# Cross-attention and a routed FFN on one core: the first routing reordered, dummy products resized, one weight load moved

## The diff under test

- VectorE: the statistics of tile 13 go from ahead of the first slots to behind the ids; the two comparisons of `experts_of` become one; several small steps (`logits`, `shares`, `held_of`, `first_values`, one `w_rest`, the normalisation of tile 13) go to later places.
- TensorE: the gate turns of tiles 12 and 13 go behind the first ids, and their logits later by as much; the dummies ahead of the ids are 28 instead of 30, 18 new ones stand between the two halves of the ids, those behind are 6 instead of 16, and those ahead of the first gathered tile's turn 4 instead of 10; `first_weights` goes from expert step 1 to 2.
- ScalarE copies the gate's turn of tile 12 behind the sigmoids and that of tile 13 behind the first gathered tile. GpSimd's `rstd` of tile 13 goes behind the first two gathers.
- The last raw weight load is issued at expert step 1 instead of at the end of attention.

```diff
-        WARM, WARM_IDS, WARM_OUT, WARM_X0 = 30, 30, 16, 10
+        WARM, WARM_IDS, WARM_HALF, WARM_OUT, WARM_X0 = 30, 28, 18, 6, 4
 # SP
             load_w(4 * E9 - 2)
-            load_w(4 * E9 - 1)
...
+                if n == 1:
+                    load_w(4 * E9 - 1)
 # TensorE: project
                     if i == NT - 1 and c == G_AT:
-                        gate_turn(NT - 3)
+                        gate_logits(NT + 1 - LAG_G)
 # first_ids
                 for q in range(2 * K1):
+                    if q == K1:
+                        warm(WARM_HALF, WARM_LATE)
                     pe.wait_ge(v1_ok, q // K1 + 1)
 # drain
                 prob_turn(NT - 1)
-                gate_turn(NT + 1 - LAG_G)
                 pe.wait_ge(sub_ok, 3 * NT)
                 warm(WARM_IDS, WARM_LATE)
                 first_ids()
-                gate_logits(NT + 1 - LAG_G)
+                gate_turn(NT + 1 - LAG_G)
                 warm(WARM_OUT, WARM_LATE)
                 project(NT - 1)
-                gate_logits(NT - 3)
+                gate_turn(NT - 3)
 # expert steps
-                if s in (1, 2):
+                if s in (0, 1, 2):
                     gate_logits(NT - 3 + s)
...
-                if s == 1:
+                if s == 2:
                     first_weights()
-                if s == 2:
                     pe.wait_ge(lg_ok, NT)
 # ScalarE
             p_high(NT - 1)
-            gate_copy(NT + 1 - LAG_G)
             sigmoids(0, K1)
             act.activation(mx[:, 0, 0:1], eps[:], ACT.Silu)
+            gate_copy(NT + 1 - LAG_G)
+            first_high()
             gate_copy(NT - 3)
-            first_high()
 # VectorE: experts_of
-                for k in range(2):
-                    ins = dve.tensor_tensor(oh[:, k], by_expert(con[:, C_IOTA:C_IOTA + E9], n),
-                                            idx[:, k].unsqueeze(2).to_broadcast([P, n, E9]), ALU.is_equal)
-                link(ins)
+                link(dve.tensor_tensor(oh, by_expert(con[:, C_IOTA:C_IOTA + E9], n).unsqueeze(1).to_broadcast([P, 2, n, E9]),
+                                       idx.unsqueeze(3).to_broadcast([P, 2, n, E9]), ALU.is_equal))
 # drain
                 p_low(NT - 2)
-                stats(NT - 3)
-                aggregate(NT - 3)
                 first_slots()
-                logits(NT - LAG_G)
                 first_rows()
                 residual(NT - 2)
+                logits(NT - LAG_G)
                 first_index()
                 p_low(NT - 1)
                 ids_of(0)
-                normalise2(NT - 3)
-                logits(NT + 1 - LAG_G)
+                stats(NT - 3)
+                aggregate(NT - 3)
                 stats(NT - 2)
                 aggregate(NT - 2)
+                logits(NT + 1 - LAG_G)
                 w_rest(4 * EARLY + 3)
-                w_rest(4 * E9 - 4)
+                normalise2(NT - 3)
                 first_low()
-                logits(NT - 3)
 # fstep
+                if n == 0:
+                    w_rest(4 * E9 - 4)
+                    hidden(0)
...
+                if n == 1:
+                    logits(NT - 2)
+                    shares(0)
...
                 if n == -1:
...
+                    logits(NT - 3)
                 if n == 0:
                     normalise2(NT - 1)
-                    shares(0)
-                if n == 1:
-                    held_of(0)
...
-                if onf(n, 0):
+                if onf(n, 0) and n > 0:
                     hidden(n)
-                if n == 0:
+                if n == 1:
                     first_values()
-                    logits(NT - 2)
+                    held_of(0)
                     pick(NT - LAG_G)
-                if n == 1:
                     pick(NT + 1 - LAG_G)
 # GpSimd
-                if on(n, LAG_X1):
+                if on(n, LAG_X1) and n < NT:
                     rstd(n - LAG_X1)
...
                 if n == -1:
+                    rstd(NT - 3)
                     rstd(NT - 2)
```

## The computation

```python
x = x + xattn(layernorm(x), ctx, ctx, mask, Wq, Wk, Wv, Wo, bo)
h = layernorm(x).reshape(-1, 256)
scores = sigmoid(h @ gate.T + bias)                  # 9 experts
top, sel = top_k(scores, 2);  top = top / (top.sum(-1) + 1e-20)
cw = einsum('tk,tke->te', top, one_hot(sel, 9))
out = 0
for e in range(9):
    out += cw[:, e:e+1] * ((silu(h @ w1[e].T) * (h @ w3[e].T)) @ w2[e].T)
x = x + out
```

## Baseline

| what | value |
|---|---|
| time, median of 3 runs | 422.72 us (421.77 to 423.09) |
| the profiled execution: time, span | 424.6 us, 422.8 us |
| busy, share of the span: PE, DVE, ACT, POOL | 96%, 65%, 60%, 60% |
| mean granted clock of TensorE | 0.984 |
| granted clock 170 to 176, 176 to 182, 182 to 188 us | 1.00, 0.88, 0.83 |
| granted clock 188 to 194, 194 to 200, 200 to 206 us | 1.00, 0.72, 1.00 |
| busy share of the DMA engines 176 to 182, 182 to 188, 188 to 194 us | 0.08, 0.64, 0.81 |

### Profiler output for the unedited kernel

One profiled execution on the slowest core, in us unless ns is written; L12 is line 12 of the kernel. 1 busy time (PEld: TensorE's weight loads), 2 busy tenths in 40 slices (PEclk: granted clock), 3 DMA queues, 4 the chain that ended last, 5 costly groups with the idle time before them and its releaser, 6 DMA issues.

```text
span 422.8 us, 10092 instructions
## 1 busy us (share of the span) xinstructions
PE 403.8 (96%) x3150; PEld 304.1 (72%) x3150; DVE 275.9 (65%) x670; ACT 253.5 (60%) x444; POOL 253.1 (60%) x214
## 2 busy tenths in 40 slices
PE   8999999999999999798999999999999999999991
PEld 7767676777777777675777777777777777777771
DVE  1777968999999989976988854444444444444430
ACT  3759889999999996613655444444444444444430
POOL 6536789999999998262245544445444544444242
PEclk9999999999999999988999999999999999999996
DMA  7993286777676687154998968899887998887763
GB/s 220 328 347 122 73 215 189 201 207 221 185 215 185 195 231 211 51 172 92 155 130 142 149 120 125 153 139 141 141 141 141 138 133 151 144 143 142 116 69 36
DMA packets 113584, 67.73 MB, mean 160 GB/s; under 512 B 88064, under 2 KB 106880, under 8 KB 113536
## 3 DMA queue, kind: packets, MB, share of 16 engines
q1 hardware_dynamic: 105856, 56.60, 58.0%
q0 software_dynamic: 7680, 10.49, 16.5%
HBM read 36.23 MB, written 9.96 MB: 109 GB/s over the span
## 4 chain that ended last, share of the span: by engine, by line
PE 54%; issue 16%; DMA 13%; DVE 6%; POOL 5%; POOLq 3%; ACT 2%; SPq 1%; DVEq 0%; ACTq 0%
PE ps L845 15%; PE ps L675 11%; PE ps L645 10%; DMA out_rows<-work,idx_all 10%; PE ps L865 7%; PE ps L658 3%; POOL work L1739 3%; POOLq L1748 3%; DMA w_all<-in_wv 2%; PE ps L641 2%; PE ps L582 2%; PE ps L547 1%; PE ps L690 1%; DVE work L1220 1%; DMA w_all<-in_wk 1%
## 5 line engine op out<-in xcount | busy, mean ns | idle before, releaser
L845 PE MATMUL ps<-w_all,work 128*128 x960 | 151.4, 314 | 2.4 <-issue 1.9
L845 PEld LDWEIGHTS ps<-w_all,work 128*128 128x128 f16 x960 | 93.9, 98 | 49.4 <-issue 2.7
L1760 POOL DMA_INDIRECT out_rows<-work,idx_all x40 | 64.1, 1602 | 102.0 <-ACT work L1108 94.6
L1548 DVE SCALAR_TENSOR_TENSOR work<-ps,work 128x352 f32<-128x352 f32 x80 | 41.2, 523 | 66.3 <-PE ps L845 66.2
L865 PE MATMUL ps<-w_all,work 128*128 x681 | 80.8, 273 | 0.0
L865 PEld LDWEIGHTS ps<-w_all,work 128*128 128x128 f16 x681 | 66.2, 98 | 10.9 <-issue 0.2
L1673 POOL TENSOR_TENSOR w_all<-stage,w_all 128x1088 f16<-128x1088 f32 x31 | 70.1, 2261 | 5.5 <-ACT w_all L947 5.5
L1087 ACT ACTIVATE work<-ps 128x352 f32<-128x352 f32 x80 | 36.8, 463 | 53.6 <-PE ps L845 53.6
L1093 ACT ACTIVATE work<-work 128x704 f16<-128x704 f32 x39 | 30.8, 790 | 61.3 <-DVE work L1548 61.3
L1739 POOL DMA_INDIRECT work<-xn_rows,idx_all x40 | 41.1, 1026 | 32.1 <-DVE work L1541 10.5
L645 PE MATMUL ps<-w_all 128*128 128x462 f16 (+1 forms) x288 | 57.4, 336 | 0.0
(11 more groups left out here) (162 smaller groups left out, 534.1 us busy)
## 6 DMA issues: line engine op xcount, KB each, us to landing
stage<-in_wt SPq DMA_DIRECT2D x36, 544.0 KB, 4.2
work<-in_x SPq DMA_DIRECT2D x30, 128.0 KB, 2.4
out_rows<-work SPq DMA_DIRECT2D x18, 128.0 KB, 2.4
xn_rows<-work SPq DMA_DIRECT2D x18, 128.0 KB, 2.6
w_all<-in_x SPq DMA_DIRECT2D x1, 1536.0 KB, 14.6
work<-work SPq DMA_TRANSPOSE x78, 3.6
w_all<-in_wq SPq DMA_DIRECT2D x4, 256.0 KB, 6.6
w_all<-in_wv SPq DMA_DIRECT2D x2, 512.0 KB, 8.2
```

The costliest lines, as they stand in the source:

```text
L845: mm = pe.matmul(ps[:, c, 0:half], xt[:, t % 2, block, :], weights(wbase + off, half), start=(k == 0 and n == 0), stop=(k == KD - 1 and n ...
L1548: dve.scalar_tensor_tensor(out=sg[:, t % 2, cols], in0=ps[:, 2 + c, 0:HID // 2], scalar=1.0 / SP_W, in1=sg[:, t % 2, cols], op0=ALU.mult, ...
L1760: pool.indirect_dma_start(out=acc, out_offset=bass.IndirectOffsetOnAxis(ap=idx_all[:, t:t + 1], axis=0), in_=yb[:, t % 2], in_offset=None, ...
```

## Measured

About level: a run takes 0.38% less time than it did.

| | before | after |
|---|---|---|
| median of 22 runs each | 422.48 us (421.12 to 424.32) | 421.03 us (419.24 to 422.99) |
| ratio | | 0.9962, 95% interval 0.9949 to 0.9974 |
| the profiled execution: time, span | 424.6, 422.8 us | 419.24, 417.4 us |

The kernel became faster by 0.4%, some 1.5 us, where 4.2 us had been forecast. The two profiled executions differ by 5.4 us, much more: that of before took longer than any of the 22 runs, and that of after was the shortest of them. A comparison of these two traces alone overstates the change.

A forecast was written before the change was run, and what follows sets the result against it. The prediction took a chain from the last attention tiles to the first expert steps (ids, their products, first gather, its turn) as the bound. Its terms, 2.0 + 1.2 + 1.0 = 4.2 us off 422.7, gave 418.5 us, range 416.4 to 421.0.

The forecast's parts named there:

- the two gains that were forecast: First expert products earlier, 2.0 us; shorter wait and less slow clock at the second gathered tile, 1.2 + 1.0 us.
- The other 2.2 us: At the second gathered tile, with one load instead of two: 1.2 us of wait and 1.0 us of slow clock go.
- The start: From ids to first expert products: together about 2.7 us earlier, of which 2.0 was taken.
- 0.8 from earlier ids: On VectorE: statistics off the chain, aggregate, one logit sum and one merged comparison put the ids about 0.8 us earlier.
- 0.7 from fewer dummies behind them: On TensorE after the ids: 16 dummy products become 6, saving about 0.7 us.
- 1.2 from a fast clock in the last projection: Last projection: 12 products at 109 instead of 213 ns, 1.2 us, if dummies between the ids' halves keep the clock up.
- The feared delay by the moved normalisation: On VectorE: one tile's normalisation now precedes the first gathered tile's low half, so 2.0 us was taken, not 2.7.
- The waiting for the second tile: TensorE waits 1.95 us behind two loads and a transpose; one load instead of two takes 1.2 us off.
- the slow clock behind it: After the second tile's wait: 12 products take 3.19 us, later ones about 1.9; 1.0 us was to go.
- the term: Second gain: one load instead of two ahead of the second tile's transpose, 1.2 us of wait and 1.0 of slow clock.
- reaches the end in full: From the third expert step TensorE runs without gaps, so an earlier start shows at the end almost in full.

## Afterwards

### Why the prediction was wrong on the size

**The main cause.** The kernel became 0.4% faster, by 1.5 us and not by 4.2: of the two gains that were forecast, only the first is there in an ordinary execution. The first expert products start 2.6 us earlier in every trace of the changed kernel: 30.8 to 30.9 us after a common point in the last attention tiles, where the kernel before needed 33.4 to 33.5 us. The other 2.2 us were a wait of 1.95 us for the second tile's rows and a slow clock behind it; a second trace of the unchanged kernel waits 0.37 us there and has no slow clock. Of the 2.6 us, 2.2 come from the dummy products: with their old numbers put back and all else of the change kept, the way took 33.1 us in the trace and the kernel 423.18 us, where the changed kernel took 420.57 and the kernel before 422.14 on the same chip. That about 1 us of the 2.6 is lost again before the end is an estimate, from the start of the traces and the medians. No pair of traces shows it: the stretch from the first expert products to the second tile's down products took 20.4 to 22.0 us in four traces of the changed kernel and 20.5 us in the second trace of the kernel before.

**The start: right, and a little too small.** The prediction counted 2.7 us, 0.8 from earlier ids, 0.7 from fewer dummies behind them and 1.2 from a fast clock in the last projection, and took 2.0 of it. By the two first traces the ids came 0.5 us earlier, the stretch from them to the projection became 0.7 us shorter and the projection's first 12 products 1.1 us (2.56 to 1.47 us); 0.3 us came from the dummies ahead of the first gathered tile's turn, 4 instead of 10, which the sum had left out. The feared delay by the moved normalisation did not come.

The granted clock between 176 and 182 us was 0.77 to 0.88 in the four traces in which TensorE has a gap of 1.1 us between the two halves of the ids, whatever else they changed, and 1.00 in the seven in which 18 dummies stand there. That the filled gap keeps the clock up is what these traces say; no run filled or emptied the gap alone. How often untraced executions were slow is known only roughly, from their mean clock: with the old dummies in the otherwise changed kernel 7 of 10 runs had 0.989 or less and a median of 423.58 us, 3 had 0.992 or more and a median of 420.26 us; of the changed kernel all 30 had 0.992 or more; but so had 18 of 57 of the kernel before, and these were no faster than its others (422.5 us both). The Trainium skill, "TensorE: Matmul & The Clock Gate", Part 1, says that the clock is held back by default and, of a kernel's start, that the place at which it is released differs from run to run. That a stretch in mid-kernel differs so as well is only suggested here, by the mean clocks.

**The waiting for the second tile: the step that failed.** The prediction took 1.2 us off a wait of 1.95 us ahead of the second tile's products and 1.0 us off the slow clock behind it, and laid both to two weight loads issued ahead of a transpose. A second trace of the unchanged kernel, with the same two loads in the same place, waits 0.37 us and has no slow clock behind it, as the transpose landed after 3.9 us and not 5.5. With the last load moved out of the way and nothing else changed, a trace still shows 1.77 us of waiting behind the one load that is left. And the changed kernel has the wait too, in some executions: 0.10, 0.43, 1.56 and about 0 us in four traces. The slow clock did not follow from the wait either: in three traces that wait 1.43 to 1.77 us the 12 products behind took 1.96 us, not 3.19. So the number of loads alone does not set the wait, and in an ordinary execution there were no 2.2 us to win. The profiled execution of before, at 424.6 us longer than all of its 22 timed runs, should have been a warning.

In the longest executions the term may be real. Of 79 timed runs of the kernel before 10 took 424.1 us or more, 6 of them on one chip; of 78 runs of kernels with the late load (12 of them with nothing else changed) none took more than 423.8 us. Only one execution of the kernel before that long was traced, the first, so that this wait is what made the others long is not shown.

The loads' traffic has a part in it that is not settled. With the last but one load moved behind that transpose, the transpose landed in 2.6 us, but the load then met the transpose of the first hidden tile, which took 7.47 us; TensorE waited 2.08 us there, and the time was that of the changed kernel (0.9958 of before). With the last two loads cut to a sixteenth the kernel took 419.71 us, 0.9935 of before against 0.9962 for the changed kernel, with intervals that overlap. The Trainium skill, "DMA: Bandwidth & Descriptors", section "Queues, rings and completion order", says that a DMA engine takes the descriptors of one queue's ring in order; the transpose of 7.47 us, issued 0.6 us behind a load of 544 KB on the same queue, is in line with that, though no run shows the order itself.

**The load's move: the gains do not add.** With the last load put back into its old place the changed kernel took 425.77 us, 0.9% above before: SP was at the two loads for 4.58 us, 3.8 of them waiting for the slot that the second fills, which is freed by work that the change had moved behind the first expert products, and the transpose was issued only then. In the new order the load has to move. But in the old order the move alone, with the first expert products no earlier than before, gave 0.9956 of before (0.9930 to 0.9982; 0.8 us by the medians, 1.9 by the ratio). By its time alone it cannot be told from the whole change (0.9962). The rest of the change, with the late load and the old dummies, gave nothing (1.0011). So the earlier start is one way to the 0.4%, and not the only one; the prediction added the two gains in full, and together they bring less than their sum. Why is not shown. Sorted by mean clock, the runs with the load moved alone had a median of 420.56 us (5 runs at 0.992 or more) and 422.55 us (7 others), while the kernel before took 422.5 us at either; that would fit a load that pays only where the clock is not slowed, but the groups are small and were formed afterwards.

**What was overlooked.** The product that lays out the routing weights (`first_weights`) moved one expert step later, and in the first trace of the changed kernel the chain that hangs on it (two weight copies on ScalarE, then VectorE's weight remainder, then the ranks of the second routing) is the last to arrive. TensorE waits 0.7 to 0.8 us ahead of these ranks in all four traces of the changed kernel, also in the one that has waited 1.56 us for the second tile. In the old order it waits 0.71 us where the second tile's wait is short (0.37 us), and not at all in the two traces where that wait is long (1.77 and 1.95 us). So the wait as such is not new; what the later product adds to it is not shown, as no run undid this move alone.

**What held.** From the second tile's down products to the end, all traces need 212.1 to 212.6 us, whatever came before. So what is gained or lost ahead of that point reaches the end in full, and what ate the gain lies before it.

**What stays open.** Where the estimated 1 us is lost (the wait for transposed rows and the wait ahead of the ranks are the candidates), why the late load and the earlier start do not add, and why one program's transpose lands after 3.9 us in one execution and 5.5 in another.

### To carry over

Before a wait in a trace is counted as a gain, see whether the profiled execution is a typical one: compare its time with the timed runs, and look at a second trace; waits on transfers vary between executions of one program where the compute chain ahead does not. Where TensorE has a gap just ahead of work that sets the end, and the clock falls behind it, try filling the gap, and judge that by many runs, not by one trace. Test each gain alone and both together before adding them. When a step on one engine is moved later, follow what waits for it on the other engines: a load in an in-order queue, or a product that frees the next copies, can stop what was to become faster.

### What the runs showed of the hardware

- One program, two executions: the transpose of one tile, issued 3.6 us after two loads of 544 KB in both, landed after 5.5 and 3.9 us. The range over all runs for transposes in these steps was 2.4 to 7.5 us.
- TensorE's clock fell in mid-kernel behind a gap of 1.1 us in all four traces that have the gap (granted clock 0.77 to 0.88 between 176 and 182 us) and stayed at 1.00 in the seven with 18 dummies in it. The same 12 products of 256 columns took 2.56 us at the lower of the clock's two levels (1.2 GHz) and 1.47 us at the full one (2.4 GHz).
- A wait of TensorE of 1.43 to 1.77 us was followed by the full clock in three traces (12 products in 1.96 us, granted clock 1.00); one of 1.95 us and one of 4.30 us were followed by a slow stretch (the 12 products in 3.19 and 2.86 us, granted clock 0.72 between 194 and 200 us in both).
